# Flamingo block: the inverse root and k's low halves of the first two pairs, moved from GpSimd to VectorE

### What is the reference?

```python
def _rmsnorm(t):
    return t * jax.lax.rsqrt(jnp.mean(t * t, axis=-1, keepdims=True) + EPS)

q = x @ Wq.T                                   # x is layer-normed
k = k_raw of (context @ [Wk, Wv].T)
q = _rmsnorm(q); k = _rmsnorm(k)
attn = softmax(q @ k.T * HEAD_DIM ** -0.5)
x = x + tanh(g_xattn) * (attn @ v)
x = x + tanh(g_ffn) * (silu(ln(x) @ Wg.T) * (ln(x) @ Wu.T)) @ Wd.T
```

### What was edited?

For pairs 0 and 1 alone, the three iterations of the inverse root and the low halves of k leave GpSimd's list and go into VectorE's. The iterations stand right behind the guess of the same pair, and k's low halves right behind q's. The third operation of an iteration is written as nt * (-1) + 1.5 on VectorE, where it was 1.5 - nt on GpSimd. The later pairs stay as they were.

```diff
+            def newton(s, n):
+                dve.wait_ge(*((S["newton"], s.part(n, NEWTON)) if n else (S["seeded"], s.done())))
+                v.tensor_tensor(nt[:, :], half_ms[:, :], rqk[:, :], ALU.mult).then_inc(S["nt1"], 1)
+                dve.wait_ge(S["nt1"], s.part(n + 1, NEWTON))
+                v.tensor_tensor(nt[:, :], nt[:, :], rqk[:, :], ALU.mult).then_inc(S["nt2"], 1)
+                dve.wait_ge(S["nt2"], s.part(n + 1, NEWTON))
+                v.tensor_scalar(nt[:, :], nt[:, :], -1.0, 1.5, ALU.mult, ALU.add).then_inc(S["nt3"], 1)
+                dve.wait_ge(S["nt3"], s.part(n + 1, NEWTON))
+                v.tensor_tensor(rqk[:, :], rqk[:, :], nt[:, :], ALU.mult).then_inc(S["newton"], 1)
...
+            def k_low(s):
+                dve.wait_ge(S["hi_k"], s.done())
+                for a in range(2):
+                    last = v.tensor_tensor(kz_rows(s, 1, a), k32(a), kz_rows(s, 0, a), ALU.subtract)
+                last.then_inc(S["lo_k"], 1)
...
                 guess(at(0))
+                newton(at(0), 0)
+                newton(at(0), 1)
+                newton(at(0), 2)
                 ones()
                 t_lo(at(1))
                 first_norm(at(2))
                 split_weights(2)
                 zero_kz(kz_lent)
                 first_mean(at(3))
                 sums_of_squares(at(1))
                 half_means(at(1))
                 qk_norm(at(0))
                 guess(at(1))
+                newton(at(1), 0)
+                newton(at(1), 1)
+                newton(at(1), 2)
                 q_high(at(0))
                 q_low(at(0))
+                k_low(at(0))
                 t_lo(at(2))
...
                 q_high(at(1))
                 q_low(at(1))
+                k_low(at(1))
                 split_weights(4)
...
@@ GpSimd's fill @@
                 rstd(at(2), ve1, rstd1, "1")
-                newton(at(0), 0)
-                newton(at(0), 1)
-                newton(at(0), 2)
                 variance(at(3), mv1, ve1, "1")
                 rstd(at(3), ve1, rstd1, "1")
-                newton(at(1), 0)
-                k_low(at(0))
-                newton(at(1), 1)
-                newton(at(1), 2)
                 variance(at(4), mv1, ve1, "1")
                 rstd(at(4), ve1, rstd1, "1")
-                k_low(at(1))
                 newton(at(2), 0)
```

### What does the profiler show before the change?

The page is one execution under the profiler, slowest core; times in us unless marked ns, Lnnn a source line. Parts: engine busy times, 40 slices in busy tenths (PEclk is TensorE's granted clock), DMA queues, the critical chain, the costliest instruction groups (busy, mean ns, idle before and its releaser), DMA issues.

```text
span 497.0 us, 13852 instructions
## 1 busy us (share of the span) xinstructions
PE 459.7 (92%) x5504; PEld 394.9 (79%) x5504; DVE 344.4 (69%) x784; ACT 266.2 (54%) x586; POOL 307.8 (62%) x647
## 2 busy tenths in 40 slices
PE   2576788998999999999999999999999999999997
PEld 2565665787988898889988898889988898779887
DVE  5767877777578867787678867787678866753441
ACT  3446666655466635664466635764466635651340
POOL 1777675677567765777567755777567756741340
PEclk9869889999999999999999999999999999999999
DMA  6288876245455336434465437334464335310101
GB/s 205 84 147 134 130 120 150 56 86 87 87 128 84 66 66 116 75 69 86 87 128 86 68 68 116 75 63 86 87 129 65 65 56 88 65 30 1 44 0 44
DMA packets 117136, 42.58 MB, mean 86 GB/s; under 512 B 102992, under 2 KB 116304, under 8 KB 117072
## 3 DMA queue, kind: packets, MB, share of 16 engines
q1 hardware_dynamic: 112800, 37.50, 42.5%
q10 hardware_dynamic: 4272, 4.20, 2.7%
HBM read 12.32 MB, written 4.19 MB: 33 GB/s over the span
## 4 chain that ended last, share of the span: by engine, by line
PE 75%; POOL 6%; DVE 5%; DMA 4%; issue 4%; SPq 2%; ACT 2%; POOLq 0%; DVEq 0%; ACTq 0%
PE bank L402 22%; PE bank L404 19%; PE bank L403 19%; PE bank L474 5%; PE bank L459 4%; PE bank L484 2%; PE bank L492 2%; DMA kT<-kz 2%; SPq L331 1%; POOL nt L1153 1%; POOL nt L1155 1%; POOL nt L1151 1%; PE bank L413 1%; PE bank L416 1%; DMA stage<-w_qkv 1%
## 5 line engine op out<-in xcount | busy, mean ns | idle before, releaser
L1173 POOL TENSOR_TENSOR h_lo<-hb,h_hi 128x512 fp32r<-128x512 f32 x64 | 83.4, 1309 | 52.2 <-ACT h_hi L697 52.1
L402 PE MATMUL bank<-yT_hi,wup_hi 128*128 128x512 f32 x256 | 105.8, 413 | 0.5 <-DVE hb L938 0.4
L404 PE MATMUL bank<-yT_hi,wup_lo 128*128 128x512 f32 x256 | 101.1, 395 | 0.0
L403 PE MATMUL bank<-yT_lo,wup_hi 128*128 128x512 f32 x256 | 100.7, 393 | 0.0
L402 PE MATMUL bank<-wdn_hi,h_hi 128*128 128x256 f32 x256 | 74.3, 290 | 0.1
L637 ACT ACTIVATE p<-bank 128x512 f32<-128x512 f32 x128 | 69.2, 596 | 8.4 <-PE bank L459 8.3
L404 PE MATMUL bank<-wdn_hi,h_lo 128*128 128x256 f32 x256 | 71.9, 281 | 0.0
L403 PE MATMUL bank<-wdn_lo,h_hi 128*128 128x256 f32 x256 | 71.9, 281 | 0.0
L1164 POOL TENSOR_TENSOR kz<-qk,kz 128x256 f16<-128x256 f32 x58 | 43.4, 769 | 45.3 <-ACT kz L676 45.3
L697 ACT ACTIVATE h_hi<-hb 128x512 fp32r<-128x512 f32 x64 | 40.3, 629 | 57.9 <-DVE hb L943 56.7
L402 PE MATMUL bank<-wqkv_hi,tT_hi 128*128 128x256 f32 x192 | 60.2, 313 | 9.6 <-DVE tT_lo L839 5.6
(11 more groups left out here) (73 smaller groups left out, 938.7 us busy)
## 6 DMA issues: line engine op xcount, KB each, us to landing
xbuf<-x SPq DMA_DIRECT2D x32, 128.0 KB, 3.6
cbuf<-ctx_in SPq DMA_DIRECT2D x32, 128.0 KB, 3.0
out<-obuf ACTq DMA_DIRECT2D x7, 512.0 KB, 3.2
stage<-w_up SPq DMA_DIRECT2D x4, 512.0 KB, 4.1
stage<-w_down SPq DMA_DIRECT2D x2, 512.0 KB, 4.6
kT<-kz SPq DMA_TRANSPOSE x58, 4.4
stage<-w_qkv SPq DMA_DIRECT2D x2, 384.0 KB, 4.2
out<-obuf ACTq DMA_DIRECT2D x4, 128.0 KB, 1.7
```

What stands on the lines that cost most here:

```text
L402: mm(o, lh, rh, start=first, stop=False)
L403: mm(o, lh, rl, start=False, stop=False)
L404: return mm(o, ll, rh, start=False, stop=last)
L1173: g.tensor_tensor(h_lo[:, c, :], hb[:, c % 3, :], h_hi[:, c, :].bitcast(F32), ALU.subtract).then_inc(S["h_lo_done"], 1)
```

### How fast was the old version?

| | before |
|---|---|
| time, median of 3 runs | 498.34 us (497.24 to 498.4) |
| profiled execution | 498.78 us, span 497.0 us |
| PE busy | 459.7 us (92%) |
| VectorE (DVE) busy | 344.4 us (69%) |
| ScalarE (ACT) busy | 266.2 us (54%) |
| GpSimd (POOL) busy | 307.8 us (62%) |
| mean granted TensorE clock | 0.979 |

### Did it help?

New time over old: 1.0151, so slower.

The change made the kernel slower: 505.62 us (504.34 to 506.73) against 497.79 us for the kernel before on the same chip, a ratio of 1.0151 (95% interval 1.0133 to 1.0169). The difference of the medians is 7.8 us, and so is that of the two profiled spans (504.8 against 497.0 us).

The account below looks back on a forecast made before the run. The prediction took a dependent chain through VectorE and GpSimd to bound the pipeline fill, with PE busy afterwards. It summed 1.7 + 2.5 + 0.7 + 0.7 - 2.2 = +3.4 us, for 501.7 us, range 497.3 to 505.0.

Parts of the forecast that it names:

- A slower engine was no loss, because it was a second engine: At pair 1's half means VectorE had waited only 0.81 us for GpSimd, nearly all a faster pair 0 root gives back.
- The price of one operation: Iterations on VectorE: 0.21 us per operation on 64 columns, so 12 x 0.21 = 2.5 us for each pair.
- Pair 0's net cost: Ahead of pair 2's low half of transposed input: +2.5 us less the 0.8 of waiting, +1.7 us.
- What the chain would give back: VectorE's 2.22 us gap at 35.44, waiting for pair 2's iterations, closes as VectorE is late anyway: 2.2 us back.
- The transposing transfers: Further on in the chain, k's low halves of pair 1 on VectorE add 0.7 us.
- A later start is a later end: After the fill PE is over 90% busy to the end, so the fill's delay, +3.4 us, stays.
- The way to the other side: Fill: transposing transfers absorb the delays; pair 0's shorter root saves 3.0 us, 495.3 us; faster by over 0.3%: chance 0.15.

### Why the prediction had the direction right and the size wrong

**The main cause.** The iterations of the first two pairs are 24 short operations, 3.0 us for a pair on VectorE. They were put into VectorE's ordered list ahead of the work that lets TensorE project the next pair and lets the transposing transfers start. TensorE projects a pair from its transposed input, which has a high half (from ScalarE) and a low half (from VectorE). Pair 2's, with its high half ready at 25.89 us, got its low half only from 29.55 us on, 6.9 us later than before. The iterations moved alone, with k's low halves left on GpSimd, cost 7.0 us (ratio 1.0141); the whole change cost 7.8 (1.0151). With the whole change in place and pair 1's three iterations merely put five operations further back, where VectorE would have waited 3.35 us, 3.0 us came back. The Trainium skill says the same of the list: the page "PSUM — Partial Sum Buffer", section "Engine vs sequencer instructions", calls the queues of ScalarE, VectorE and GpSimd strict FIFO (first in, first out). The trace agrees: the low half could have started for 3.7 us, and VectorE spent 2.0 of them on pair 1's iterations and the rest on q's halves and k's low halves of pair 0, which stood ahead of it.

The mean clock of TensorE does not explain the difference. It was 0.966 of full speed in the profiled execution after and 0.979 before, but an execution of the kernel after with a mean of 0.976 took 504.34 us and one of the kernel before with the same mean 497.25.

**A slower engine was no loss, because it was a second engine (right).** The prediction said that the faster inverse root of pair 0 could give back only the 0.81 us that VectorE had waited for it. Moving pair 0's iterations alone made the kernel 2.9 us slower, though in that run they ended at 17.92 us instead of 20.55. GpSimd had done them beside VectorE's other work; in the kernel after it stands idle for 12.44 us up to 35.31.

**The price of one operation (too low).** The prediction took 0.21 us for each of the twelve, the time of an operation with one tensor as input, so 2.5 us a pair. From start to start the trace shows 0.26 us for the products of two tensors and 0.23 for the others, 3.0 us a pair. That is 0.5 us for each pair.

**Pair 0's net cost (the first step that failed in size).** The prediction took the price of pair 0's iterations, subtracted all of the 0.81 us that VectorE had waited for them, and had +1.7 us. The trace has +2.9 (norm of pair 0 at 24.05 instead of 20.78 us, less 0.36 by which the chain began later behind a weights transfer), and moving pair 0's iterations alone measured +2.9. Besides the price, two waits that it did not look at make the difference. VectorE now waits 1.09 us for pair 1's squares, where it took the sums at 19.12 us without a wait; and a wait of 0.51 us for pair 1's transposed input, at 15.75 us before, is gone: 3.0 - 0.81 - 0.51 + 1.09 = +2.8 us.

The new wait comes with the pace of TensorE's projection of pair 1. The projection started 2.90 us later than before, and VectorE came to the sums 2.85 us later, so the later start alone would have left no wait. But its matmuls followed each other every 0.12 us at a granted clock of 1.00 (2.4 GHz) in the trace before, after a pause of 1.57 us, and every 0.21 us at 0.50 (1.2 GHz, from 20 to 22 us) after, behind a pause of 3.88; so the squares began 2.94 us after its first matmul instead of 1.68. That the longer pause caused it is not shown: with only k's low halves moved, the projection started at 16.82 us, nearly as early as before, and also ran at 0.21 us, and VectorE waited 1.03 us for the squares.

**What the chain would give back (too high).** The prediction gave back 2.2 us at VectorE's wait for pair 2's iterations, because VectorE would be late anyway. But they start from VectorE's guess, so they moved with it: VectorE still waited 1.04 us, and the norm of pair 2 came 5.7 us late (43.36 instead of 37.65 us) after 6.9 at pair 2's transposed input, so 1.2 us were given back. That came from GpSimd: before, pair 2's iterations started 2.3 us after the guess, behind k's low halves of pair 1; after, 0.1 us behind it. They then took 6.9 us instead of 5.9.

**The transposing transfers (the step that was missing).** This is the step that failed in kind and not only in size. The prediction counted k's low halves of pair 1 as 0.7 us of VectorE's time. What counted was their place. On GpSimd they were done beside VectorE, and SyncE could issue pair 1's transposing transfers of k at 31.74 us; behind q's halves on VectorE they let it do so only at 41.09. q's transfer follows k's in SyncE's list, so q's halves of pair 2 and pair 1's scores waited, and from a lateness of 5.7 us at the norm of pair 2 the chain went to 7.8 at the norm of pair 4 (62.89 instead of 55.05 us). With the whole change in place and k's low halves of pair 1 put six operations earlier in VectorE's list, 3.0 us came back (502.60 us).

**A later start is a later end (right).** The prediction said that TensorE is busy to the end after the fill, so that a delay of the fill stays. The norm of pair 4 is 7.8 us late, and so is the last instruction (504.8 instead of 497.0 us).

**The sum.** Predicted: 4.9 us at pair 2's transposed input, 0.7 for k's low halves of pair 1, 2.2 given back, +3.4 us. In the trace: 6.9 - 1.2 + 2.1 = +7.8 us. Of the 4.4 us that were missing, 2.0 are at pair 2's input (1.2 for pair 0, 0.5 for the price of pair 1's iterations, 0.36 for the later begin of the chain), 1.0 in what was given back and 1.4 at the transfers. The parts measured alone (7.0 for the iterations, 2.1 for k's low halves) add to 9.1; the excess of 1.3 is within their intervals, but the traces show a part that they share. Both lead to the same stretch near 44 us, one by pair 2's iterations on GpSimd and one by the transfers. With the iterations alone, the low halves of k stand ahead of pair 2's iterations on GpSimd, and VectorE waits 3.00 us there; in the whole change that wait is 1.04 us, and the transfers end last.

**The way to the other side (did not happen).** The prediction's rival was that the transposing transfers hold the fill up and VectorE does not, so that VectorE's delays vanish and the shorter inverse root of pair 0 saves 3.0 us. The transfers did not absorb the delays; they added to them. Nor did VectorE's added work cost by itself where the list had a wait to hold it, as the move of pair 1's iterations shows. What of the loss stays after both moves together was not tried.

### What carries over to other kernels?

An operation that moves to a faster engine can cost what it delays behind it in that engine's list, with all that this in turn feeds: matmuls, and the loads and transfers in another list behind the one that is held back. So price the move by the start of the next operations that release other engines, and look for a wait in the list that is long enough to hold the moved work. A slow engine that does a job beside the busy one, and early, can be worth more than the fast one that does it in little over half the time (3.0 us for 5.5), but ahead of other work.

### What was not expected of the hardware?

The operations of the iterations take about 0.3 us each on GpSimd, but of pair 2's two took 1.23 and 1.18 us in the kernel after. By the timeline of VectorE after, each lies beside a split of 1,024 columns of weights:

```profile
36.19 1.22 DVE L816 TENSOR_TENSOR wup_lo<-stage,wup_hi 128x1024 fp32r<-128x1024 f32 x1
...
40.98 1.34 DVE L816 TENSOR_TENSOR wup_lo<-stage,wup_hi 128x1024 fp32r<-128x1024 f32 x1
```

GpSimd's long operations run from 36.35 to 37.58 and from 41.32 to 42.50 us, each ending within 0.2 us of the split beside it. The kernel before has two such operations too, of 1.19 us at 17.02 and of 1.15 us at 34.43, beside splits that start at 16.68 and 34.10. The Trainium skill, in "GPSIMD Engine Reference", section "Specifications", says that GpSimd shares its interfaces to SBUF, the on-chip memory, with VectorE and contends with VectorE's instructions that have two SBUF inputs, as this one has. The trace agrees; no run took the split away to show it.
